# Attention scores from fp32r halves: two 64-row matmuls in place of one deep bf16 matmul

**Profile.** How to read it: one execution, slowest core, us unless ns; L and a number is a source line. 1 busy time by engine, 2 the same in 40 slices (tenths; PEclk the granted TensorE clock), 3 DMA queues, 4 the chain that set the end, 5 groups by cost and what they waited for, 6 DMA issues and landing times. The chain is left out here.

```text
span 3563.3 us, 54815 instructions
## 1 busy us (share of the span) xinstructions
PE 3139.5 (88%) x18240; PEld 2589.5 (73%) x18240; DVE 2303.4 (65%) x4893; ACT 1317.5 (37%) x1835; POOL 575.7 (16%) x559
## 2 busy tenths in 40 slices
PE   4998957999999999935699999999999999986766
PEld 2776755788777877724388888888888888875665
DVE  4776647667666766578666666666666666636776
ACT  1444433223222322213344444444444444434443
POOL 0110110000000000033011111111111111123443
PEclk7999978999999999956699999999999999997888
DMA  3010024223222322133400000000000000001111
GB/s 113 19 36 18 24 85 133 86 72 99 84 87 74 95 86 80 63 106 130 140 16 18 18 18 18 18 18 18 18 18 18 18 18 18 15 13 51 50 50 38
DMA packets 144558, 186.71 MB, mean 52 GB/s; under 512 B 25252, under 2 KB 88356, under 8 KB 143916
## 3 DMA queue, kind: packets, MB, share of 16 engines
q1 hardware_dynamic: 143708, 184.68, 16.9%
q10 hardware_dynamic: 720, 0.40, 0.1%
HBM read 147.76 MB, written 33.03 MB: 51 GB/s over the span
## 5 line engine op out<-in xcount | busy, mean ns | idle before, releaser
L1832 PEld LDWEIGHTS at_out<-at_values,at_prob 128*128 128x128 f32 x8192 | 1034.1, 189 | 79.2 <-issue 0.6
L1832 PE MATMUL at_out<-at_values,at_prob 128*128 (+1 forms) x8192 | 1053.0, 280 | 0.0
L1899 DVE TENSOR_REDUCE at_half_max<-at_max 128x1 f32<-128x512 f32 x1024 | 659.0, 686 | 425.4 <-PE at_max L1797 419.6
L1874 ACT ACTIVATE at_prob<-at_score 128x1024 f32<-128x1024 f32 x512 | 523.7, 1023 | 746.3 <-PE at_score L1807 744.5
L1092 ACT ACTIVATE moe_hidden<-moe_hidden,moe_b 128x512 f32<-128x512 f32 x320 | 219.4, 688 | 655.0 <-PE moe_hidden L125 594.3
L1797 PE MATMUL at_max<-at_k_stack,at_q_stack 96*128 96x512 bf16 x1024 | 324.2, 386 | 26.3 <-DMA at_k_stack<-parts_dram 15.4
L1763 POOL TENSOR_TENSOR at_product<-at_mixed,at_weight 128x1024 f32<-128x1024 f32 x64 | 123.3, 1926 | 1141.7 <-DVE at_weight L1954 1141.7
L1807 PE MATMUL at_score<-at_q_stack,at_k_stack 120*128 120x512 bf16 x1024 | 306.7, 380 | 0.4 <-ACT at_prob L1874 0.4
L123 PE MATMUL moe_hidden<-moe_x_t_hi,moe_w_hi 128*128 128x512 f32 x640 | 256.5, 401 | 25.5 <-PEq L922 21.0
L1208 DVE TENSOR_TENSOR moe_hidden<-moe_hidden,moe_spread 128x512 f32<-128x512 f32 x256 | 176.7, 690 | 150.5 <-ACT moe_hidden L1092 147.5
L124 PE MATMUL moe_hidden<-moe_x_t_lo,moe_w_hi 128*128 128x512 f32 x640 | 255.2, 399 | 0.0
(11 more groups left out here) (362 smaller groups left out, 4784.5 us busy)
## 6 DMA issues: line engine op xcount, KB each, us to landing
moe_spread<-expert_weights_dram SPq DMA_DIRECT2D x512, 128.0 KB, 2.9
parts_dram<-pj_parts SPq DMA_DIRECT2D x16, 768.0 KB, 3.5
at_q_stack<-parts_dram SPq DMA_DIRECT2D x384, 32.0 KB, 1.7
at_k_stack<-parts_dram SPq DMA_DIRECT2D x384, 32.0 KB, 1.7
moe_x<-x_ga_dram SPq DMA_DIRECT2D x16, 512.0 KB, 4.3
moe_load_staging<-in_moe_w_dram SPq DMA_DIRECT2D x16, 512.0 KB, 5.0
ga_x_ln<-in_x_dram SPq DMA_DIRECT2D x4, 1024.0 KB, 5.6
ga_x_res<-in_x_dram SPq DMA_DIRECT2D x4, 1024.0 KB, 5.3
```

The lines of the kernel that those rows point to most:

```text
L1832: mm = pe.matmul(bank[:, place:place + V_USED], prob[head.half][:, j, t * P:(t + 1) * P], values[:, b * TILES + j, 0:V_USED], start=(j == ...
L1874: act.activation(prob[scoring.half][:, t], score_ps[t % 2][:], ACT.Exp).then_inc(prob_ready, 1)
L1899: vec.tensor_reduce(half_max[:, t, half:half + 1], max_ps[half][:], X_AXIS, ALU.max).then_inc(max_read, 1)
```

**Old kernel.**

| | before |
|---|---|
| time, median of 3 (lowest to highest) | 3564.89 us (3562.59 to 3565.04) |
| the profiled execution's own time, and its span | 3565.09 us, 3563.3 us |
| busy share of the span | PE 88%, PEld 73%, DVE 65%, ACT 37%, POOL 16% |
| mean granted TensorE clock (1.00 is 2.4 GHz) | 0.93 |
| 1800 to 2100 us (attention): busy of 300 us | PE 299.8, PEld 252.4, DVE 193.9, ACT 128.8, POOL 56.8; clock 1.00 |
| 1640 to 1740 us (projection): busy of 100 us | PE 57.5, PEld 49.0, DVE 67.1, ACT 32.4, POOL 23.5; clock 0.65 |
| max matmuls (L1797), 96 rows x 512, bf16 | 1024, mean 386 ns |
| score matmuls (L1807), 120 rows x 512, bf16 | 1024, mean 380 ns |
| mix matmul instructions (L1832), f32 | 8192, mean 280 ns |
| reads of the maxima by DVE (L1899) | 1024, mean 686 ns |

**Task.**

```python
q = _lin(xn, Wq, bq).reshape(b, n, H, HD) / np.sqrt(HD)
k = _lin(xn, Wk, bk).reshape(b, n, H, HD)
score = jax.nn.softmax(jnp.einsum('bihd,bjhd->bhij', q, k), axis=-1)
v = _lin(xn, Wv, bv).reshape(b, n, R, HD)
out = jnp.einsum('bhij,bjrd->bihrd', score, v)
...
comp = jnp.concatenate([qv, out], axis=-1) @ Ws.T + bs
comp = jax.nn.softmax(comp, axis=3)
out = (comp * out).sum(axis=3).reshape(b, n, DIM)
```

**Modification.** q and k are split into two fp32r parts each and stored so. Three products of parts (high-high, low-high, high-low) are kept, 48 rows. Each stack holds these rows and the shift rows twice, in partitions 0 to 63 and 64 to 127. The first 512 columns of a max or score product are computed from the upper copy, the other 512 from the lower copy; each matmul has 64 rows. The two matmuls write to different PSUM banks. 14 DMAs load a head's stacks (12 before), two of them with zeros for shift rows, and they wait for the constants.

```diff
-SPLITS = 3
+SPLITS = 2
...
-        parts = sb("parts", [P, 2, KT, SPLITS, SEQ], BF16)
+        parts = sb("parts", [P, 2, KT, SPLITS, SEQ], F32R)
...
                         vec.wait_ge(part_ready, at(trip, QK_USES, n + 1))
-                        vec.tensor_tensor(tmp, tmp, out[0], ALU.subtract).then_inc(vec_step, step.one())
-                        step.wait()
-                        vec.tensor_copy(out[1], tmp).then_inc(vec_step, step.one())
-                        step.wait()
-                        vec.tensor_tensor(out[2], tmp, out[1], ALU.subtract).then_inc(parts_ready, 1)
+                        vec.tensor_tensor(out[1], tmp, out[0].bitcast(F32), ALU.subtract).then_inc(parts_ready, 1)
...
-    TERMS = 6
-    STACK = TERMS * HEAD_DIM
-    SHIFT = SPLITS * TILES
-    FULL = STACK + SHIFT
+    HALVES = SEQ // 512
+    ROWS = P // HALVES
+    HALF_TILES = TILES // HALVES
+    SHIFT_AT = 2 * HEAD_DIM
+    SHIFT = SPLITS * HALF_TILES
+    Q_BLOCKS = ((0, 0), (0, 1), (1, 3))
+    K_BLOCKS = ((0, 0), (1, 1), (0, 3))
...
+        def rows(half):
+            return slice(half * ROWS, (half + 1) * ROWS)
...
+        def columns(half):
+            return slice(half * 512, (half + 1) * 512)
...
-                    for n, (q_part, k_part) in enumerate(((0, 0), (1, 0), (2, 0), (0, 1), (1, 1), (0, 2))):
-                        for which, part, stack, landed in ((0, q_part, q_stack, q_in), (1, k_part, k_stack, k_in)):
-                            sp.dma_start(stack[head.slot][n * HEAD_DIM:(n + 1) * HEAD_DIM, :],
-                                         parts_d[which, b, part, bass.ds(h * HEAD_DIM, HEAD_DIM), :]
-                                         ).then_inc(landed[head.slot], 16)
+                    for half in range(HALVES):
+                        for which, blocks, stack, landed in ((0, Q_BLOCKS, q_stack, q_in), (1, K_BLOCKS, k_stack, k_in)):
+                            for part, block in blocks:
+                                row = half * ROWS + block * HEAD_DIM
+                                sp.dma_start(stack[head.slot][row:row + HEAD_DIM, :].bitcast(F32),
+                                             parts_d[which, b, part, bass.ds(h * HEAD_DIM, HEAD_DIM), :]
+                                             ).then_inc(landed[head.slot], 16)
+                        sp.dma_start(shift_rows(head.slot, half).bitcast(F32), zeros[:]).then_inc(q_in[head.slot], 16)
...
+                sp.wait_ge(constants, 1)
                 load(Head(0, 0))
...
-                for buffer, value in [(max_cols[:], 0.0), (ident[:], 0.0), (mask[:], 0.0)] + [
-                        (k_stack[n][STACK:P, :], 1.0) for n in range(SLOTS)]:
+                for buffer, value in [(max_cols[:].bitcast(F32), 0.0), (ident[:], 0.0), (mask[:], 0.0), (zeros[:], 0.0)] + [
+                        (stack[n][half * ROWS + SHIFT_AT:half * ROWS + SHIFT_AT + HEAD_DIM, :].bitcast(F32), value)
+                        for n in range(SLOTS) for half in range(HALVES) for stack, value in ((q_stack, 0.0), (k_stack, 1.0))]:
...
-                            pe.matmul(max_ps[half][:], q_stack[head.slot][0:STACK, t * P:(t + 1) * P],
-                                      k_stack[head.slot][0:STACK, half * 512:(half + 1) * 512],
+                            pe.matmul(max_ps[half][:], q_stack[head.slot][rows(half), t * P:(t + 1) * P],
+                                      k_stack[head.slot][rows(half), columns(half)],
                                       start=True, stop=True).then_inc(max_full[half], 1)
...
-                            mm = pe.matmul(score_ps[j % 2][:, half * 512:(half + 1) * 512],
-                                           k_stack[head.slot][0:FULL, j * P:(j + 1) * P],
-                                           q_stack[head.slot][0:FULL, half * 512:(half + 1) * 512],
+                            mm = pe.matmul(score_ps[j % 2][:, columns(half)],
+                                           k_stack[head.slot][rows(half), j * P:(j + 1) * P],
+                                           q_stack[head.slot][rows(half), columns(half)],
                                            start=True, stop=True)
```

More of the change, by code:

```diff
@@ L1418, in trip_of @@
                         sp.dma_start(parts_d[which, trip, :, m * P:(m + 1) * P, :].rearrange("s p n -> p s n"),
-                                     parts[:, which, m]).then_inc(parts_stored, 16)
+                                     parts[:, which, m].bitcast(F32)).then_inc(parts_stored, 16)
                     sp.wait_ge(values_ready, at(trip, TILES, TILES))
@@ L1617, in stage_attention @@
     ALL = BATCH * HEADS
-    TERMS = 6
-    STACK = TERMS * HEAD_DIM
-    SHIFT = SPLITS * TILES
-    FULL = STACK + SHIFT
+    HALVES = SEQ // 512
[5 more added lines that the diff above has]
+    K_BLOCKS = ((0, 0), (1, 1), (0, 3))
     SLOTS = 4
-    HALVES = SEQ // 512
     GROUP = 3
@@ L1632, in stage_attention @@
         values = sb("values", [P, BATCH * TILES, V_WIDTH])
-        q_stack = [sb(f"q_stack{n}", [P, SEQ], BF16) for n in range(SLOTS)]
-        k_stack = [sb(f"k_stack{n}", [P, SEQ], BF16) for n in range(SLOTS)]
+        q_stack = [sb(f"q_stack{n}", [P, SEQ], F32R) for n in range(SLOTS)]
+        k_stack = [sb(f"k_stack{n}", [P, SEQ], F32R) for n in range(SLOTS)]
+        zeros = sb("zeros", [SHIFT, 512])
         prob = [sb(f"prob{n}", [P, TILES, SEQ]) for n in range(2)]
         half_max, q_max = sb("half_max", [P, TILES, HALVES]), sb("q_max", [P, TILES])
-        max_cols = sb("max_cols", [P, P], BF16)
-        ident = sb("ident", [P, P], BF16)
-        mask = sb("mask", [P, TILES])
+        max_cols = sb("max_cols", [P, P], F32R)
+        ident = sb("ident", [P, P])
+        mask = sb("mask", [P, HALF_TILES])
         mixed = [sb(f"mixed{n}", [P, TILES, V_USED]) for n in range(2)]
@@ L1646, in stage_attention @@
         out_ps = [room.ps(f"out{n}", [P, 512]) for n in range(2)]
-        turned_ps = max_ps[0][:].bitcast(BF16)[:, 0:P]
+        turned_ps = max_ps[0][:, 0:P]
         values_in = room.sem("values_in")
@@ L1658, in stage_attention @@
         composed, pool_step, vec_step = sem("composed"), room.sem("pool_step"), room.sem("vec_step")
-        STACK_DMAS = TERMS
+        Q_DMAS, K_DMAS = HALVES * (len(Q_BLOCKS) + 1), HALVES * len(K_BLOCKS)
         AHEAD_STEP = 0
@@ L1700, in stages, with shift_rows @@
             return [u.back(n) if there(n) else None for n in (0, 1, 2, 3, -1)]
+        def rows(half):
+            return slice(half * ROWS, (half + 1) * ROWS)
+        def columns(half):
+            return slice(half * 512, (half + 1) * 512)
+        def shift_rows(slot, half):
+            first = half * ROWS + SHIFT_AT
+            return q_stack[slot][first:first + SHIFT, columns(half)]
         def max_work(maxima, following, t):
@@ L1746, in _ @@
                 step.wait()
[L1747 to L1751, removed]
+                for half in range(HALVES):
+                    for part in range(SPLITS):
+                        pool.affine_select(out=mask[:], in_=mask[:], compare_op=ALU.not_equal, fill=1.0,
+                                           base=-(half * ROWS + SHIFT_AT + part * HALF_TILES), pattern=[[-1, HALF_TILES]],
+                                           channel_multiplier=1).then_inc(const_step, step.one())
+                        step.wait()
                 pool.memset(product[:, 0, 0, 0:1], 0.0).then_inc(constants, 1)
@@ L1789, in max_tile @@
                         if t == 0:
-                            pe.wait_ge(q_in[head.slot], head.slot_at(16 * STACK_DMAS))
-                            pe.wait_ge(k_in[head.slot], head.slot_at(16 * STACK_DMAS))
+                            pe.wait_ge(q_in[head.slot], head.slot_at(16 * Q_DMAS))
+                            pe.wait_ge(k_in[head.slot], head.slot_at(16 * K_DMAS))
                         for half in range(HALVES):
@@ L1845, in step_of @@
                             pe.wait_ge(max_split, maxima.at(1, 1))
-                            pe.transpose(turned_ps, max_cols[:], ident[:]).then_inc(max_turned, 1)
+                            pe.transpose(turned_ps, max_cols[:].bitcast(F32), ident[:]).then_inc(max_turned, 1)
                         if mixing:
@@ L1904, in split_max @@
                         vec.tensor_reduce(q_max[:], half_max[:], X_AXIS, ALU.max, negate=True).then_inc(vec_step, step.one())
[L1905 to L1914, removed]
+                        high, low = (max_cols[:].rearrange("p (g n) -> p g n", g=HALVES)[
+                            :, :, SHIFT_AT + part * HALF_TILES:SHIFT_AT + (part + 1) * HALF_TILES] for part in range(SPLITS))
@@ L1916, in spread_max @@
+                        whole = q_max[:].rearrange("p (g n) -> p g n", g=HALVES)
+                        step.wait()
+                        vec.tensor_copy(high, whole).then_inc(vec_step, step.one())
+                        step.wait()
```

(10 more changed lines are left out.)

**Estimate beforehand.** The prediction took TensorE to bound the attention stage. From 3565 us it took 113 for overlap and 25 in the projection, and added 20 at attention's start: about 3447 us, predicted as 3445 us, range 3350 to 3540 us.

**After the run.** Slower: a run takes 0.58% more time than it did.

| | before | after |
|---|---|---|
| time, median | 3564.55 us (3562.59 to 3565.04) | 3583.17 us (3582.05 to 3590.95) |
| ratio after/before | | 1.0058, 95% interval 1.0041 to 1.0075 |
| profiled span | 3563.3 us | 3580.2 us |

The change makes the kernel slower by 0.6%, some 19 us. The forecast was 3445 us, in a range of 3350 to 3540 us.

A forecast was written before the change was run, and what follows sets the result against it.

The forecast's parts named there:

- TensorE bounds attention, with no gaps: Attention: TensorE matmuls follow each other without a gap, 2.74 us a tile; VectorE has slack and shouldn't take over.
- The two matmuls of a pair overlap: Attention's max and score pairs: matmuls run side by side; perfect overlap takes 0.43 us off a tile, 222 us in all.
- What going between whole and half use costs: Attention: waiting loads and two switches per tile leave about half the perfect overlap, 0.22 us a tile, about 113 us.
- fp32r operands: Attention's max and score weights become fp32r: 4-byte loads take 189 ns where bf16 ones take 97 ns.
- The small terms: Projection about 25 us less from dropped VectorE work; attention start 20 us more from 16 GpSimd fills and loads behind.
- The strongest way to the other side: Attention: halves gain no more than switches cost, one 0.19 us load exposed per tile: 97 us more, about 3657 us; slower 0.12.

The follow-up runs named there:

- five more rounds per head: Changed kernel with the max pair issued in the middle of the mix in a head's first five tiles, not beside the score pair: 3710.87 us, ratio 1.041.
- the same move in the kernel without halves: Kernel before the change, with the max pair likewise issued in the middle of the mix in a head's first five tiles: 3592.31 us, ratio 1.0078.

**Why the prediction was wrong.**

The forecast was 3445 us; 3583.17 us was measured.

**TensorE bounds attention, with no gaps.** Right. It is busy 299.8 of 300 us in the kernel before and 300.0 after. VectorE, which the prediction put at some 75% in a shorter tile, was busy 186.1 of 300 us, against 193.9 us before.

**The two matmuls of a pair overlap.** Right, and better than feared: perfect overlap was put at 0.43 us off a tile. Two 64-row loads stand in 0.19 us, where one takes 183 ns, and two matmuls in 0.51 us, where one takes 497 ns. Worked out from three kernels, an overlapped pair saves 0.243 us, about one whole matmul, or 0.49 us a tile. The Trainium skill, page "TensorE: Matmul & The Clock Gate", section "The mechanism", says that matmuls in different row groups of the array run at the same time, a few ns apart; the trace agrees, as 0.51 us for two matmuls of 0.497 us puts their starts some 0.01 us apart.

**What going between whole and half use costs.** This is the step that failed. The prediction took half of the perfect overlap off a tile, 0.22 us or 113 us in all, and so left 0.21 us per tile, 109 us, for the switches and the exposed loads. Measured were nearly nothing off a steady tile (2.74 to 2.73 us) and 0.41 us more per head of eight tiles. Against the same fp32r stacks with whole matmuls (3598.05 us) the halves brought 15 us. The main cause of the result is that each round into half matmuls and back costs 0.41 us, nearly what the two overlapped pairs of a tile save (2 x 0.243 us). With five more rounds per head and the same work the changed kernel went from 3583.17 to 3710.87 us, 0.413 us per round; the same move in the kernel without halves left its tile at 2.74 us. With the max product alone in halves, which keeps 8 of the 9 rounds and half the overlap, the kernel took 3680.9 us, slower than with no halves at all. A head has 9 rounds, since the max pair in the middle of one mix stands alone: 9 x 0.413 = 3.72 us paid, 16 x 0.243 = 3.89 us saved. Over 64 heads the rounds cost 238 us, where the prediction had left 109 us.

The trace shows where a round's time lies. The first load on either side of a switch starts with its matmul and not ahead of it, and the mix, whose instructions are the same, takes 2.07 us and not 1.87 us. The idle time before its loads went from 79.2 to 174.4 us. The Trainium skill, page "TensorEngine Tiling (Array Packing)", section "Key Properties", says that a change of tiling mode drains TensorE. The runs fit that, as no load was done ahead across a switch, and give the price, 0.41 us per round with 4-byte weights. In the kernel with five more rounds 0.19 us of a round stands on the side of the mix and 0.21 us on the side of the halves, and a 4-byte load takes 0.19 us: by size nearly all of it is a load standing in the open at each switch. Of that only the halves' side was tested: with bf16 in the halves, whose loads are 0.09 us shorter, 0.11 us of each tile went away between the max and the score pair. The prediction's price of an exposed load, 0.19 us, was right for one switch; a tile has two.

**fp32r operands.** The prediction used the loads' 189 ns against 97 ns only inside the halves, and put no term for fp32r itself. With fp32r stacks and whole matmuls a head took 0.58 us more than with bf16 (22.762 against 22.187 us), 37 us over 64 heads. So per head: + 0.58 + 3.72 - 3.89 = + 0.41 us, and 26 us over 64 heads. From the 113 us that were forecast to that loss, the rounds make 129 us and fp32r 37 us, and the better overlap gives back 27 us (249 us saved, where perfect overlap was put at 222 us). With bf16 parts in the same halves (two parts each, their lower bits left out) the kernel took 3509.58 us, 54 us less than before the change. Its head is 0.73 us below the kernel before, 47 us in all, and 1.14 us below the fp32r halves. So the kernel with halves was faster than the kernel before in bf16 and not in fp32r, whose wider loads make the halves' side of each round longer; but even in bf16 attention gained under half of the 113 us.

**The small terms.** Right in kind and near in size. The projection became 29.6 us shorter, where 25 us were forecast: VectorE's busy time in the same 160 us went from 129.1 to 105.3 us. The start of attention got 20.5 us longer, where 20 us were forecast: sixteen fills of 0.945 us and the loads behind them. 26 + 20.5 - 29.6 = 16.9 us, which is what lies between the spans. That it fits so well is partly luck: the stages ahead of the projection were 3.7 us shorter, and filling and emptying the pipeline with the stages behind it as much longer.

**The strongest way to the other side** was named rightly: that the halves overlap "only as much as the switches cost". Its price, one more load of 0.19 us per tile, and the chance of 0.12 for slower, were not: the small terms came out much as forecast, and still the kernel was slower. The rows read before the change had no switch of this kind in them, so they gave no size for its cost, and the range should have reached to where it takes the whole gain.

**What to carry to other kernels.**

Count the times that the array goes between whole and split use, and not the matmuls that get shorter: here a round cost 0.41 us and an overlapped pair of 512 columns brought 0.24 us, so a split with two pairs in a round brings 2 x 0.243 - 0.413 = 0.07 us over whole fp32r matmuls. That more pairs side by side would pay better follows from these numbers and was not run. If the array is split, narrow weights help: bf16 halves made 3509.58 us where fp32r halves made 3583.17 us, 1.14 us per head, of which 0.58 us is what fp32r costs with whole matmuls too. Only the halves' weights were made narrow; the mix's were not tried. Setup that moves in front of a stage's first load (here 16 fills) is paid in full.

**What the runs showed of the hardware that was not expected.**

With the mix on 64 rows too, so that nearly every matmul of the stage used half of the array's rows, the granted clock stayed at 0.50 (1.2 GHz) for the whole stage, from 1730 to 4120 us. TensorE had no idle time in it from 1800 to 4080 us. The clock had been at 0.50 in the 30 us before the stage's first matmul, while TensorE was idle, and didn't rise; in the kernel with halves for max and score alone it was 1.00 from 1780 us on, 50 us after the first matmul. The kernel took 4488.52 us. Why was not tested: the run shows only that a busy TensorE was not enough.

Whole matmuls of the same 512 columns cost more in fp32r: the max and the score pair took 0.56 and 0.46 us of a tile, and 0.44 and 0.43 us in bf16. The mix leg was 0.09 us shorter, so the tile was 0.06 us longer.

The 64-row loads of the two halves ran beside each other (two in 0.19 us), where two whole fp32r loads took 0.30 us.
